# Writing out the loops of a three-part attention and FFN kernel, and moving three mask tiles a round from GpSimd to VectorE

### What is the reference?

```python
# B, S, D, H = 8, 512, 512, 16; DK = 32; all float32
q, k, v = heads(layernorm(x) @ Wq.T + bq), heads(ctx @ Wk.T + bk), heads(ctx @ Wv.T + bv)
scores = q @ k.T / sqrt(DK)                      # per batch and head: 512 x 512
scores = where(mask == 0, -1e9, scores) + bias   # mask per batch, bias per head
x = x + (softmax(scores) @ v) @ Wo.T + bo
z = layernorm(x)
r = clip((layernorm(z) * ln_g + ln_b) @ router_W.T + router_b)   # 256 experts, top 8 of softplus(r)
dyn = ((z . unit(U)[idx]) * weights(r)) @ unit(V)[idx] * gamma
x = x + gelu(z @ W1.T) @ W2.T + dyn              # W1: 2048 x 512
```

### What was edited?

The loops of the sequencers are written out in all three parts, for every engine, so that counts on which semaphores are awaited are constants; and `DVE_NBM`, the list of query tiles of a round whose last head VectorE does alone, has six members in place of three (1, 3, 5, 7, 9, 11 in place of 1, 5, 9).

```diff
 def walk_rounds(eng, step, last, steps, rounds):
-    for j in range(steps):
-        step(0, j, True)
-    with eng.Fori(1, rounds) as g:
+    for g in range(rounds):
         for j in range(steps):
             step(g, j, True)
     for j in range(last):
...
         def walk(eng, body):
-            with eng.Fori(0, B - 1) as b:
-                body(b, True)
-            body(B - 1, False)
+            for b in range(B):
+                body(b, b < B - 1)
...
-    DVE_NBM = (1, GQ + 1, 2 * GQ + 1)
+    DVE_NBM = (1, 3, 5, 7, 9, 11)
...
             round_of(0, True)
-            with sp.Fori(1, ROUNDS - 1) as g:
+            for g in range(1, ROUNDS - 1):
                 round_of(g, False)
...
         def walk(eng, body):
-            body(0, 0, True)
-            with eng.Fori(0, B // 2 - 1) as r:
-                body(2 * r + 1, 1, True)
-                body(2 * r + 2, 0, True)
-            body(B - 1, 1, False)
+            for b in range(B):
+                body(b, b % 2, b < B - 1)
```

### What does the profiler show before the change?

The page is one execution under the profiler, slowest core; times in us unless marked ns, Lnnn a source line. Parts: engine busy times, 40 slices in busy tenths (PEclk is TensorE's granted clock), DMA queues, the critical chain, the costliest instruction groups (busy, mean ns, idle before and its releaser), DMA issues.

```text
span 2021.9 us, 35826 instructions
## 1 busy us (share of the span) xinstructions
PE 1848.3 (91%) x11736; PEld 1382.2 (68%) x11736; DVE 1025.4 (51%) x2378; ACT 794.4 (39%) x1720; POOL 913.0 (45%) x729
## 2 busy tenths in 40 slices
PE   6999994798999999999788999999999989999998
PEld 5888882455555555555476877777777777877787
DVE  5555553788878778778653322424124241242411
ACT  3222222688878778788431211213112121121200
POOL 0112115899999999999312222131221312213121
PEclk9999996899999999999888999999999999999999
DMA  8787877535325334431322464454535545355453
GB/s 275 259 308 263 299 258 252 184 127 188 107 87 191 122 108 149 146 127 43 133 90 78 145 205 129 157 183 152 175 126 162 182 155 168 125 166 182 130 194 119
DMA packets 196374, 336.13 MB, mean 166 GB/s; under 512 B 10353, under 2 KB 51953, under 8 KB 196209
## 3 DMA queue, kind: packets, MB, share of 16 engines
q1 hardware_dynamic: 191856, 317.11, 47.3%
q0 software_dynamic: 4352, 16.78, 2.3%
HBM read 266.74 MB, written 67.11 MB: 165 GB/s over the span
## 4 chain that ended last, share of the span: by engine, by line
PE 40%; DVE 5%; ACT 4%; issue 2%; DVEq 0%; POOL 0%; ACTq 0%
PE n_ps_h L1384 15%; PE n_ps_y L1403 13%; PE n_ps_m L1320 9%; PE n_ps_y L1320 2%; PE n_ps_m L1314 1%; DVE n_w L1092 1%; ACT n_g_f L1274 1%; DVE n_sel L1101 1%; DVE n_hl L1115 1%; ACT L1274 1%; ACT L1258 1%; ACT L1255 1%; DVE n_w L1096 0%; DVE n_w L1089 0%; ACT n_u L1255 0%
## 5 line engine op out<-in xcount | busy, mean ns | idle before, releaser
L622 POOL TENSOR_TENSOR a_t_s<-a_pos,a_bias_t 128x512 f32<-128x512 f32 x488 | 604.2, 1276 | 18.9 <-PE a_ps_t L665 18.4
L1001 POOL TENSOR_TENSOR n_g_l<-n_g_f,n_g_h 128x512 fp32r<-128x512 f32 x128 | 184.3, 1440 | 694.0 <-DVE n_g_h L1174 694.0
L799 ACT ACTIVATE a_t_s<-a_t_s,a_nmax 128x512 f32<-128x512 f32 x512 | 364.3, 716 | 42.6 <-DVE a_nmax L744 42.6
L744 DVE CUSTOM_DVE_ANT_0 a_t_s<-a_ps_s,a_t_s 128x512 f32<-128x512 f32 x488 | 309.2, 688 | 126.2 <-PE a_ps_s L654 90.0
L1384 PE MATMUL n_ps_h<-n_zT_h,n_w 128*128 128x512 f32 x1024 | 348.1, 402 | 12.4 <-issue 10.3
L665 PEld LDWEIGHTS a_ps_t<-ident,a_t_s 128*128 128x128 f32 x2048 | 229.4, 146 | 152.6 <-issue 102.3
L1174 DVE CAST n_g_h<-n_g_f 128x512 fp32r<-128x512 f32 x128 | 54.6, 426 | 533.7 <-ACT n_g_f L1274 533.7
L1403 PE MATMUL n_ps_y<-n_w,n_g_h 128*128 128x512 f32 x1024 | 316.0, 390 | 0.0
L665 PE MATMUL a_ps_t<-ident,a_t_s 128*128 128x128 f32 x2048 | 290.6, 287 | 23.8 <-ACT a_pT L786 23.8
L1274 ACT ACTIVATE n_g_f<-n_ps_h 128x512 f32<-128x512 f32 x128 | 75.8, 598 | 565.7 <-PE n_ps_h L1384 565.6
L1384 PEld LDWEIGHTS n_ps_h<-n_zT_h,n_w 128*128 128x128 f32 x1024 | 199.4, 195 | 55.7 <-issue 11.0
(11 more groups left out here) (160 smaller groups left out, 2451.8 us busy)
## 6 DMA issues: line engine op xcount, KB each, us to landing
n_w<-wf_d SPq DMA_DIRECT2D x256, 512.0 KB, 4.2
a_pos<-pos_d SPq DMA_DIRECT2D x32, 1024.0 KB, 5.8
a_bias_t<-in_bias POOLq DMA_DIRECT2D x16, 1024.0 KB, 7.5
p_c_raw<-in_ctxT SPq DMA_DIRECT2D x8, 1024.0 KB, 7.2
p_x_raw<-in_x SPq DMA_DIRECT2D x8, 1024.0 KB, 9.3
p_m_raw<-in_mask SPq DMA_DIRECT2D x8, 1024.0 KB, 11.5
k_d<-p_k_s SPq DMA_DIRECT2D x8, 1024.0 KB, 10.7
pos_d<-p_pos SPq DMA_DIRECT2D x8, 1024.0 KB, 9.4
```

The costliest lines, as they stand in the source:

```text
L622: pool.tensor_tensor(out=t_s[:, j % NN, i, :], in0=pos[:, b, qt, :], in1=bias_t[:, i, qt, :], op=ALU.subtract).then_inc(nbm_pool, 1)
L744: dve.tensor_tensor_reduce(t_s[:, j % NN, i, :], ps_s[:, i, :], added, 1.0, 3.0e38, ALU.add, ALU.min, nmax[:, j % NN, i:i + 1]).then_inc(s ...
L799: act.activation(t_s[:, j % NN, i, :], t_s[:, j % NN, i, :], ACT.Exp, scale=-1.0, bias=nmax[:, j % NN, i:i + 1], accum_out=total[:, j // 2 ...
L1001: pool.tensor_tensor(out=g_l[:, f % NG, :], in0=g_f[:, f % NG, :], in1=g_h[:, f % NG, :].bitcast(F32), op=ALU.subtract).then_inc(g_low, 1)
```

### What were the times without the change?

| what | us or share |
|---|---|
| median of three runs | 2020.8 |
| the profiled execution, its own time | 2023.7 |
| its span in the profile | 2021.9 |
| TensorE matmuls busy | 1848.3 (91%) |
| VectorE busy | 1025.4 (51%) |
| GpSimd busy | 913.0 (45%) |
| ScalarE busy | 794.4 (39%) |
| mask minus bias on GpSimd, whole kernel (L622) | 604.2, 488 tiles |
| TensorE's first score product, longest wait for k | 21.5 |
| granted TensorE clock, mean | 0.964 |

### Did it help?

The edit saved 2.6% of the run time.

The change made the kernel faster: 1969.3 us median of four runs (1966.7 to 1971.8) against 2021.2 us for the kernel before; ratio 0.9744, 95% interval 0.9725 to 0.9763. That is 51.9 us; 36 were forecast, and the time lies just under the forecast range.

What follows compares the result with a forecast made beforehand. The prediction took GpSimd's mask tiles to bound the attention and TensorE the last part. From 2020.8 us it took 28 us for the attention, 8 for the last part and nothing for the first: 1985 us, range 1970 to 2004.

Steps and rivals of the forecast that it cites:

- its larger term: Attention: 28 us less, from mask tiles taken off GpSimd and part of the loop's way back.
- GpSimd's mask tiles bound the attention: Attention: GpSimd sets about 79.9 us a round; 24 tiles of 1.24 us moved take 29.7 us off it.
- GpSimd's ring: Attention, 420 to 490 us: ring still full from the start, so TensorE got 728 matmuls through, against 673 later.
- The loop's way back in the attention: Attention: six issue waits of the score product, 19.5 us; 2 to 3 us of it counted as gain.
- the two limits: Attention: a round takes about 79.9 us at GpSimd's pace; the other engines could do it in 73.8.
- The cap on the attention: Attention: the other engines' pace of 73.8 us a round caps the gain at about 6 us a round.
- VectorE has room: Attention: 24 added operations, 16.6 us, take VectorE from 65.5 to 67.6 us of a round of about 75.
- The last part: Last part: TensorE bounds; loop's two ways back show 4.05 and 3.40 us of issue, slower matmuls after; 8 us less.
- The first part: First part: the loop's way back leaves no gap on TensorE, so no gain.
- The way to the other side: Last part: some ten times more fetch stalls of about 4 us; late VectorE cancels attention's gain; 2035 us; slower: 0.04.

### Why was the prediction wrong?

The direction was right and so were the two places; the sum of 36 us was too small by 16, and its larger term stood on the wrong cause.

**"GpSimd's mask tiles bound the attention": the step that failed.** GpSimd was 97% busy from 490 to 910 us, and idle only behind TensorE; from this the forecast took it for the engine that sets the pace, and booked about 25 us to the 24 tiles taken from it. It also read the fast stretch from 420 to 490 us (728 matmuls, against 673 from 630 to 700) as the time in which GpSimd's ring was still full; it is the stretch without a way back of the loop, the first of which comes at 501 us. With the tiles alone moved, and the loops left, the kernel took 2019.2 us, 1.6 less: GpSimd's idle time went from 18.9 to 41.2 us, and a round with a way back took 80.0 us in place of 79.5. Its high share was real, but it has four query tiles of room ahead, and caught up whenever TensorE stood. The limit was TensorE, at 19.3 busy of every 20 us between the starts of rounds, and the stalls at those starts.

**The loop's way back in the attention: under-sized.** It was counted as 2 to 3 us in all, out of six stalls of issue with 19.5 us. The main cause of the whole outcome lies here: each way back of TensorE's loop cost 5.3 us in the mean, 3.3 of stall and 2.0 because TensorE then ran its next matmuls, some 40, wholly or in part at the lower clock. There were six, about 32 us. With TensorE's program alone written out in the attention the last part started 22 us earlier; with all loops written out and the mask tiles left on GpSimd the kernel took 1978.7 us, 42 of the 52 us.

**The mask tiles after that.** Once the ways back are gone, GpSimd really is the next limit (70.00 of 70 us busy, 669 to 734 matmuls in 70 us at full clock), and moving three tiles a round is worth 9.5 us (1978.7 to 1969.3). The two profiles lie 11.2 us apart: 8.4 gained in the six rounds (76.2 us each to 74.8) and 6.4 in the first, 1.9 lost in the last part and 1.7 elsewhere. The parts don't add up: 1.6 alone and 42.0 alone, 51.9 together. The forecast had the two limits near each other, right, but in the wrong order.

**A gain that the forecast did not have.** The first round, without a way back, became 5.6 us shorter. One VectorE instruction in it, the low half of the output weights, took 7.5 us before and 2.3 after, and TensorE waits behind it. It comes with the moved tiles, with the loops or without them (3.0 us with the tiles alone moved, 8.1 with the loops alone written out), and its cause stays open.

**The cap on the attention.** The forecast held that the other engines could do a round in 73.8 us, from a stretch that had 728 matmuls in 70 us. After the change the pace from 490 to 910 us is 4320 matmuls in 420 us, 74.7 us a round. That step was near enough, and so was the claim that VectorE has room: 62.6 of 70 us busy with the added work.

**The last part: 8 us forecast, 19.3 measured.** The mechanism was right, the size was not. The two stalls on the chain, 4.05 and 3.40 us, were counted, and nearly nothing for what follows. One way back costs 8.2 us there, the other 7.6: from the transposes at the end of a batch to the next product it is 11.85 us with the loop and 3.69 without. With the six of the attention, TensorE's eight ways back are some 48 of the 57 us between the two profiles. Two turns of a batch without a way back lost 1.6 us each to the lower clock before and not after, and that may be chance: how many turns begin so differs between kernels that have no loop there.

**The first part: nothing forecast.** The attention's first score product came 1.7 us earlier in the profile after; near enough.

**The way to the other side,** written-out programs that stall more often in their fetch, did not come: with some 31,600 instructions in the trace there is no wait for issue on TensorE's matmuls after the change.

### What carries over to other kernels?

An engine that is 97% busy and sits beside a buffer of its own is not yet the limit. Cut the stretch into windows much shorter than a round: if the bottleneck's pace is full in most of them and one dent comes back with every round, the dent is the cost, and work taken off the busy engine turns into waiting.

For a stall on TensorE, add to the idle time what the matmuls behind it take longer: here that raised the cost of a way back from 3.3 to 5.3 us. And where two limits lie within a few per cent, as here 74.7 and about 76.4 us a round, the second change pays in the rounds only after the first; try each alone and both.

### What did the hardware show that was not expected?

- A loop of the sequencer cost TensorE 2.8 to 4.2 us of standing at each way back in the attention and 10.3 us for the two in the last part, but in the first part none: its timeline from 84 to 150 us, which has a way back in it, shows no wait for issue. A turn of that loop has 168 matmuls, one of the attention's 768, one of the last part's over 1,000, each with a weight load. The Trainium skill ("Runtime: NRT & Kernel Launch", section "Instruction fetch mechanics") says that a taken branch whose target lies outside the window of instructions held forces a DMA fetch before the engine can go on; the trace fits that. Each of the attention's six stalls begins within 0.1 us of the start of a 16 KB transfer on the instruction queue (q8), as at 581.63 us, where TensorE stands from 581.62; in the last part such a transfer starts within each of the two stands (1415.99 us in the first). In the first part that queue moves nothing from 39 to 282 us, while with the loops written out it has a transfer every 23 to 30 us from 67 us on and TensorE does not stand. But no run here changed the length of a loop, so that the length decides is not shown.
- The same stand of 1.9 us at the turn of a batch was followed by the lower clock in some batches and not in others (122.7 or 121.1 us a batch, in the same kernel). What decides between them stays open.
- The ways back of VectorE's and ScalarE's loops were hidden only while GpSimd set the pace: 4221 matmuls in 420 us with them, 4224 without. With six mask tiles a round on VectorE it is 4276 with them and 4320 without, 75.4 and 74.8 us a round.
